# Scatters released by the slots, and layer 0's experts ahead of the last batch's norm

## The edit

GpSimd's scatters wait for a new semaphore that part 5 raises, and no longer for part 7. In layer 0, part 8 of the first set moves by one row of the attention, the second set's parts 4 and 5 leave the attention and stand right after it, and the first three tiles are staged after them; the last batch's norm and logits, the second set's parts 6 to 8 and all of the third set's routing go between the tiles of the first five quads. In layer 1 the first set's parts 6 and 7 leave the attention and follow the last batch's norm; the third set is routed up to its slots ahead of the first tile, the tile lists of the second and third sets are made in the first two quads, and the third set is scattered in halves: one right behind the second set's, one after the second tile's output. SyncE's loads of layer 0 are reordered to match. The layer 0 results get a buffer of their own, so that layer 1's attention no longer waits for the last of their stores; `erow` (experts' embeddings) lies in a part of W1 to make room.

```diff
...
 
-ROUTE_AT = [[[(4, 2), (4, 2), (4, 3), (5, 0), (5, 3), (5, 3), (6, 0), (6, 0), (6, 1)],
-             [(6, 2), (6, 2), (6, 3), (7, 0), (7, 3), (7, 3)]],
-            [[(5, 2), (5, 2), (5, 3), (6, 0), (6, 3), (7, 0), (7, 0), (7, 0)],
+ROUTE_AT = [[[(4, 2), (4, 2), (4, 3), (5, 0), (5, 3), (5, 3), (6, 0), (6, 1), (6, 1)],
+             [(6, 2), (6, 2), (6, 3), (7, 0)]],
+            [[(5, 2), (5, 2), (5, 3), (6, 0), (6, 3), (6, 3)],
              [(7, 2), (7, 2), (7, 3), (7, 3)]]]
...
-        yt = probT[:, :, :, :].rearrange("p u j d -> p (u j) d")
+        yt = [sb("yt", [P, 4, D]), probT[:, :, :, :].rearrange("p u j d -> p (u j) d")]
...
         gap_ready, gap_exp = sem("gap_ready"), sem("gap_exp")
+        slot_ready = sem("slot_ready")
         scat = [[sem(f"scat_{L}_{g}") for g in range(3)] for L in (0, 1)]
...
             fetch0(0, stores=0)
+            fetch0(1, stores=1)
             keep(0, NB - 1)
-            fetch0(1, stores=1)
             with sp.Fori(2, 4, 1) as q:
                 fetch0(q)
             routed(0, 1)
             fetch0(4)
+            fetch0(5)
             sp.wait_ge(route_done, 3)
             pad_tails(0, slice(0, 4))
-            fetch0(5)
+            fetch0(6)
             pad_tails(0, slice(4, 8))
-            fetch0(6)
             fetch0(7)
             routed(0, LAST)
             fetch0(8)
+            fetch0(9)
 
             sp.wait_ge(rows_ready, 2)
             sp.dma_start(mod_d[1], crow[:, :, :].rearrange("b m d -> b (m d)")).then_inc(mod_out[1], 16)
-            fetch0(9)
+            fetch0(10)
             sp.wait_ge(mod_out[1], 16)
             for k in range(MOD_PARTS):
                 load_mods_part(k)
-                fetch0(10 + k)
-            with sp.Fori(10 + MOD_PARTS, ALL[0] // 4, 1) as q:
+                fetch0(11 + k)
+            with sp.Fori(11 + MOD_PARTS, ALL[0] // 4, 1) as q:
                 fetch0(q)
...
                     ranks(1, 1)
-                post_tr(L, NB - 1)
-                router(L, NB - 1, NB)
-                pe.wait_ge(route_done, 3 * L + 1)
+                    post_tr(1, NB - 1)
+                    router(1, NB - 1, NB)
+                    pe.wait_ge(rank_read, 5)
+                    ranks(1, LAST)
                 x_tr(L, 0, 0)
                 x_tr(L, 0, 1)
                 up(L, 0, 0)
-
-                def last_ranks():
-                    pe.wait_ge(rank_read, 3 * L + 2)
-                    ranks(L, LAST)
-
-                quad(L, 0)
-                quad(L, 1, [lambda: None, last_ranks])
+                pe.wait_ge(route_done, 3 * L + 1)
+
                 if L == 1:
+                    quad(1, 0)
+                    quad(1, 1)
                     pe.wait_ge(route_done, 5)
...
                     return
-                quad(0, 2)
+                def last_post():
+                    pe.wait_ge(xT_ready[0], BIAS + 7)
+                    post_tr(0, NB - 1)
+                    pe.wait_ge(hT2_ready[0], BIAS + NB)
+
+                quad(0, 0)
+                quad(0, 1, [last_post, lambda: router(0, NB - 1, NB)])
+                quad(0, 2, [lambda: None, lambda: None, lambda: None, lambda: ranks(0, LAST)])
                 quad(0, 3)
+                pe.wait_ge(route_done, 2)
+                quad(0, 4)
                 pe.wait_ge(rank_read, 3)
-                pe.wait_ge(route_done, 2)
                 for q, part in enumerate((lambda: setup_products(1), lambda: setup_mods(1), lambda: setup_rest(1))):
-                    quad(0, 4 + q)
+                    quad(0, 5 + q)
                     part()
                 Q = NQ - HELD - 2
-                quad(0, 7)
                 pe.wait_ge(route_done, 3)
...
                 if part == 0:
-                    pool.wait_ge(route_done, 3 * L + s + 1)
+                    pool.wait_ge(slot_ready, 3 * L + s + 1)
                     for u in (0, 1):
...
                     scatter(0, 2)
+                else:
+                    scatter(1, 2, 0, 2)
                 if L == 0:
...
                 rows_out(t)
-                if t in (7, 9):
-                    scatter(1, LAST, (t - 7) // 2, 2)
+                if t == 1:
+                    scatter(1, LAST, 1, 2)
 
...
             def prob_out(L, n):
-                if L == 1 and n == 0:
-                    for h in (0, 1):
-                        act.wait_ge(st[0][h], 16 + 16 * (ALL[0] // 4))
                 act.wait_ge(pt_mm[L], BIAS + n + 1)
...
                     setup(1)
-                post(L, NB - 1)
-                if L == 0:
-                    squares(NB - 1)
-                act.wait_ge(route_done, 3 * L + 1)
+                if L == 1:
+                    post(1, NB - 1)
                 x_out(L, 0, 0)
                 x_out(L, 0, 1)
+                act.wait_ge(route_done, 3 * L + 1)
                 quad(L, 0)
...
                     return
-                quad(0, 1, [lambda: top2_exp(2)])
+                quad(0, 1, [lambda: post(0, NB - 1), lambda: squares(NB - 1)])
                 quad(0, 2)
-                quad(0, 3)
+                quad(0, 3, [lambda: top2_exp(2)])
                 act.wait_ge(route_done, 2)
...
                     link(v.tensor_reduce(slotf[:, cols], tot[:, 0:N].rearrange("p (e c) -> p c e", e=E), AX.X, ALU.add))
-                    link(v.tensor_copy(slot[L][:, cols], slotf[:, cols]))
+                    v.tensor_copy(slot[L][:, cols], slotf[:, cols]).then_inc(slot_ready, 1)
                 elif part == 6:
...
                     body(L, b)
-                if L == 1:
-                    attn_out(NB * J - 1)
-                if L == 0:
-                    moe_input(0, NB - 2, (1,))
-                router_out(L, NB - 2)
-                if L == 0:
-                    y_out(NB - 1)
-                ln2_stats(L, NB - 1)
-                deviations(L, NB, True, False, L == 0)
-                moe_input(L, NB - 1)
                 dve.wait_ge(in_moe[L], 16 * in_moe_all[L])
                 if L == 1:
                     dve.wait_ge(b2_in, 16)
                 if L == 1:
-                    for part in (4, 5, 6, 7):
-                        route(1, 1, part)
+                    attn_out(NB * J - 1)
+                    ln2_stats(1, NB - 1)
+                    deviations(1, NB, True, False, False)
+                    router_out(1, NB - 2)
+                    moe_input(1, NB - 1)
+                    route(1, 0, 6)
+                    route(1, 0, 7)
+                    route(1, 1, 4)
+                    route(1, 1, 5)
                     router_out(1, NB - 1)
-                    route(1, 2, 0)
-                    route(1, 2, 1)
-                    quad(1, 0, [lambda: route(1, 2, 2), lambda: route(1, 2, 3)])
-                    quad(1, 1, [lambda: None, lambda: None, lambda: route(1, 2, 4), lambda: route(1, 2, 5)])
-                    quad(1, 2, [lambda: route(1, 2, 6), lambda: route(1, 2, 7)])
-                    for q in range(3, NQ):
+                    for part in (1, 2, 3, 4, 5):
+                        route(1, 2, part)
+                    quad(1, 0, [lambda: route(1, 1, 6), lambda: route(1, 1, 7)])
+                    quad(1, 1, [lambda: route(1, 2, 6), lambda: route(1, 2, 7)])
+                    for q in range(2, NQ):
                         quad(1, q)
                     return
-                for part in (6, 7, 8):
-                    route(0, 1, part)
-                router_out(0, NB - 1)
-                route(0, 2, 0)
-                route(0, 2, 1)
+                moe_input(0, NB - 2, (1,))
+                route(0, 1, 4)
+                route(0, 1, 5)
                 dve.wait_ge(w1_all, 32)
                 head = experts(DVE, 0, 0, 3)
                 for r in range(3):
                     stage(r, head[r])
-                quad(0, 0, [lambda: route(0, 2, 2), lambda: route(0, 2, 3)])
-                quad(0, 1, [lambda: None, lambda: None, lambda: route(0, 2, 4), lambda: route(0, 2, 5)])
-                quad(0, 2, [lambda: route(0, 2, 6), lambda: None, lambda: route(0, 2, 7), lambda: route(0, 2, 8)])
-                quad(0, 3)
-                quad(0, 4, [lambda: silu(1)])
-                quad(0, 5, [lambda: products_out(1)])
-                quad(0, 6, [lambda: mod_columns(1), lambda: mod_rows(1, 0), lambda: mod_rows(1, 1)])
-                quad(0, 7, [lambda: rest_out(1)])
-                quad(0, 8, [lambda: output_rows(0), lambda: output_rows(1), lambda: None, lambda: output_rows(2)])
-                quad(0, 9, [lambda: None, lambda: output_rows(3), lambda: None, lambda: output_rows(4)])
-                with dve.Fori(10, NQ - HELD - 1, 1) as q:
+                router_out(0, NB - 2)
+                quad(0, 0, [lambda: (y_out(NB - 1), ln2_stats(0, NB - 1)), lambda: deviations(0, NB, True, False, True),
+                            lambda: moe_input(0, NB - 1), lambda: route(0, 1, 8)])
```

(21 more changed lines are left out.)

## The program it belongs to

```python
mod = (silu(c) @ wmod).reshape(8, 6, 1, -1)            # per layer
sa, ca, ga, sb, cb, gb = (mod[:, k] for k in range(6)) # ga, gb kept at least 0.25 from zero
x = x + ga * attention(layernorm(x) * (1 + ca) + sa)
x = x + gb * experts(layernorm(x) * (1 + cb) + sb)
...
# layer 0: 8 experts of hidden width 512, GELU. Of the 7 experts with the best raw logits, the two with
# the best normalised logit plus bonus are taken, weighted by a softmax of their two scores.
# layer 1: the one expert with the best logit, ReLU; the other seven add what they give for a zero input.
```

## The kernel as it stood

| What | Value |
|---|---|
| median of 3 runs | 616.2 us (613.69 to 619.05) |
| the profiled execution, its own time | 617.23 us |
| its span in the trace | 615.5 us |
| TensorE matmul busy | 483.0 us (78%) |
| VectorE busy | 389.5 us (63%) |
| ScalarE busy | 318.4 us (52%) |
| GpSimd busy | 250.6 us (41%) |
| chain that ended last | TensorE 41%, VectorE 30%, issue 10%, DMA 9%, GpSimd 5% |

### Profiler output for the unedited kernel

The page is one execution under the profiler, slowest core; times in us unless marked ns, Lnnn a source line. Parts: engine busy times, 40 slices in busy tenths (PEclk is TensorE's granted clock), DMA queues, the critical chain, the costliest instruction groups (busy, mean ns, idle before and its releaser), DMA issues.

```text
span 615.5 us, 12986 instructions
## 1 busy us (share of the span) xinstructions
PE 483.0 (78%) x3333; PEld 411.7 (67%) x3334; DVE 389.5 (63%) x1495; ACT 318.4 (52%) x983; POOL 250.6 (41%) x289
## 2 busy tenths in 40 slices
PE   3789996885348799999999696999995449729993
PEld 1357875665338799989969654677775348729982
DVE  6658889888564763584237953999979725704441
ACT  1266774653127466666637454677663116506661
POOL 5031111057254057610543475575211764354452
PEclk9989998998558999999999986999998559959998
DMA  6098400012112134333423137121001468776870
GB/s 181 17 348 285 145 19 18 2 47 70 59 61 74 44 112 134 86 109 91 120 72 83 39 97 170 35 60 46 18 19 37 164 235 280 253 220 215 264 226 11
DMA packets 68943, 70.28 MB, mean 114 GB/s; under 512 B 7964, under 2 KB 56055, under 8 KB 68884
## 3 DMA queue, kind: packets, MB, share of 16 engines
q1 hardware_dynamic: 61460, 52.77, 28.3%
q0 software_dynamic: 7424, 16.81, 8.5%
HBM read 43.79 MB, written 22.08 MB: 107 GB/s over the span
## 4 chain that ended last, share of the span: by engine, by line
PE 41%; DVE 30%; issue 10%; DMA 9%; POOL 5%; ACT 2%; SPq 1%; DVEq 1%; POOLq 0%; ACTq 0%
PE ps_s L701 11%; PE ps_o L708 10%; PE ps_s L589 5%; PE ps_o L605 4%; DMA W1all<-xs_scratch 4%; POOL xs_scratch L880 3%; DVE stats L1260 2%; DVE negm L1327 2%; DVE acc L1359 2%; DMA out_dram<-probT,W1all 2%; PE ps_s L595 2%; DMA yg<-ys_scratch,yslot 2%; PE ps_a L690 2%; PE ps_b L615 2%; DVE newton L1176 1%
## 5 line engine op out<-in xcount | busy, mean ns | idle before, releaser
L1084 ACT ACTIVATE V<-ps_s,b1T 128x128 f32<-128x128 f32 x448 | 128.2, 369 | 78.5 <-PE ps_s L701 78.5
L880 POOL DMA_INDIRECT xs_scratch<-R,slot x96 | 94.0, 980 | 134.3 <-DVE eid L1492 106.9
L701 PE MATMUL ps_s<-xT,W 128*128 128x128 f32 x896 | 126.5, 287 | 15.7 <-DVE W L1579 15.1
L708 PE MATMUL ps_o<-W,V 128*128 x896 | 122.4, 281 | 7.8 <-ACT V L1084 5.8
L701 PEld LDWEIGHTS ps_s<-xT,W 128*128 128x128 f32 x896 | 115.3, 201 | 19.1 <-DVE W L1579 15.0
L708 PEld LDWEIGHTS ps_o<-W,V 128*128 128x128 f32 x896 | 112.5, 197 | 9.3 <-issue 9.3
L605 PEld LDWEIGHTS ps_o<-V,probT 128*128 128x128 f32 x512 | 70.7, 202 | 35.2 <-issue 31.1
L891 POOL DMA_INDIRECT yg<-ys_scratch,yslot x64 | 63.1, 986 | 65.7 <-DMA ys_scratch<-probT 33.3
L605 PE MATMUL ps_o<-V,probT 128*128 128x128 f32 x512 | 71.7, 286 | 6.8 <-DVE R L1339 4.4
L589 PE MATMUL ps_s<-hT,gT 128*128 128x512 f32 x128 | 68.1, 620 | 5.7 <-ACT gT L968 5.7
L1567 DVE TENSOR_TENSOR probT<-ps_o,B 128x128 f32<-128x128 f32 x72 | 20.9, 290 | 73.9 <-PE ps_o L708 69.3
(11 more groups left out here) (231 smaller groups left out, 727.7 us busy)
## 6 DMA issues: line engine op xcount, KB each, us to landing
W<-in_L_ffn_W_dram SPq DMA_DIRECT2D x40, 256.0 KB, 3.8
W1all<-xs_scratch SPq DMA_DIRECT2D x40, 192.5 KB, 3.7
prob<-xs_scratch SPq DMA_DIRECT2D x72, 64.0 KB
ys_scratch<-probT SPq DMA_DIRECT2D x36, 128.0 KB, 1.8
R<-Hc SPq DMA_DIRECT2D x16, 256.0 KB, 2.8
R<-in_L_attn_q_dram SPq DMA_DIRECT2D x8, 256.0 KB, 4.2
W1all<-in_L_ffn_W_dram SPq DMA_DIRECT2D x2, 1024.0 KB, 7.4
R<-mod_scratch SPq DMA_DIRECT2D x8, 256.0 KB, 12.0
```

What stands on the lines that cost most here:

```text
L701: last = mm(ps_s[:, r % 2, c * P:(c + 1) * P], W1[:, r, c * P:(c + 1) * P], xT[:, r % 2, :], start=True, stop=True)
L708: last = mm(ps_o[:, r % 2, 0:D], hTm[:, r % 2, c, :], W2[L][:, bass.ds(e, 1), c, :].rearrange("p a d -> p (a d)"), start=(c == 0), stop=(c ...
L880: g.indirect_dma_start(out=xs_d[L], out_offset=bass.IndirectOffsetOnAxis(ap=slot[L][:, COL[L][s] + c:COL[L][s] + c + 1], axis=0), in_=R[:, ...
L1084: last = fn(hTm[:, r % 2, c, :], ps_s[:, r % 2, c * P:(c + 1) * P], ACT.Gelu if L == 0 else ACT.Relu, bias=b1T[L][:, bass.ds(e * HC + c, 1)])
```

## On the chip

| What | Before | After |
|---|---|---|
| median | 616.59 us (613.69 to 619.05, 4 runs) | 596.63 us (595.85 to 597.26, 4 runs) |
| span of the profiled execution | 615.5 us | 594.8 us |
| TensorE matmul busy | 483.0 us (78%) | 473.6 us (80%) |
| VectorE busy | 389.5 us | 388.2 us |
| GpSimd busy | 250.6 us | 253.0 us |

The account below looks back on a forecast made before the run. The prediction took the kernel as bound by the hand-over from attention to experts, where TensorE stands while VectorE routes and GpSimd scatters. It summed 12 + 6 + 11 = 29 us, so 616 becomes 587 us, range 576 to 600.

Parts of the forecast that it names:

- Layer 0's start: Layer 0, hand-over to experts: W1 staging moved ahead ends near 157 us, first expert matmul near 161 us, 19 us earlier.
- Layer 0's net gain of 12 us: Layer 0, tile 20's up matmuls: near 220 us instead of 231.95 us, as VectorE's added routing keeps part of the lead.
- Layer 1's start, 6 us: Layer 1, start of experts: 6 us earlier, as scatters wait for slots (about 5 us sooner) and routing moves (2 us).
- The third set, 11 us: Layer 1, TensorE's 13.51 us wait for third-set rows: early routing and scattering land them near 515 us, gaining 11 us.

## Review

### Why the prediction was right in its direction and range, and wrong in one term

**The main cause.** The 20 us come from filling the two hand-overs from attention to experts. With layer 1's part put back the kernel took 604.46 us beside 615.96 us before (ratio 0.9803, 0.9741 to 0.9865), so some 12 us are layer 0's; the other 8 us are layer 1's, of which 6.5 us are its experts' earlier start. Of the 29 us forecast (12 for layer 0, 6 for layer 1's start, 11 for its third set of batches) the 11 did not come, and the time lies inside the range of 576 to 600 us only because the range was wide enough for that.

**Layer 0's start: right.** The forecast had the first expert matmul near 161 us instead of 180.20 us; it came at 160.89 us. Staging of the first W1 tiles followed the second set's slots at once, and a stretch in which TensorE had stood became work. In the window of 150 to 180 us, before and after (window, length, then busy time of each engine with its instructions, granted clock, DMA share, GB/s):

```profile
150.00:180.00 30.00, 8.89 (x36) 7.06 (x34) 20.35 (x91) 4.64 (x22) 11.88 (x13) 0.54 0.19 59
```

```profile
150.00:180.00 30.00, 21.07 (x157) 19.33 (x156) 16.96 (x70) 15.02 (x59) 17.49 (x18) 0.89 0.30 91
```

TensorE (first pair) does 157 instructions there instead of 36, and its granted clock is 0.89 instead of 0.54: the kernel before started its experts at the lower level of 1.2 GHz after standing (granted clock 0.50 from 180 to 184 us, 2.08 us for a tile's up matmuls), the one after is back at 2.4 GHz with its second tile (granted clock 1.00 from 163 to 166 us, 1.06 us).

**Layer 0's net gain of 12 us: right as a sum by luck, as two errors cancel.** The forecast let VectorE's added routing keep it busy to 221 us and put the up matmuls of tile 20 there, 12 us ahead. VectorE's estimate was good: its last piece of routing ended at 219.2 us. But tile 20 was up at 213.90 us, 18.1 us ahead, because its W1 was copied at 211.96 us, ahead of the last long chain (the third set's tile list, 212.29 to 217.09 us). That chain held up the next tile, and 15.4 us were left by the 14th quad of four tiles. Then 3.6 us were lost at a place that the forecast did not look at. In layer 1's first batch ScalarE waits for gathered rows, in the kernel before

```profile
373.69 0.83 ACT L1039 ACTIVATE acc<-yg,weight 128x128 f32<-128x128 f32 x2 [8.76 <-DMA yg<-ys_scratch,yslot]
```

and after

```profile
360.48 0.40 ACT L1045 ACTIVATE acc<-yg,weight 128x128 f32<-128x128 f32 x1 [11.13 <-DMA yg<-ys_scratch,yslot]
362.40 0.40 ACT L1045 ACTIVATE acc<-yg,weight 128x128 f32<-128x128 f32 x1 [1.53 <-DMA yg<-ys_scratch,yslot]
```

12.7 us instead of 8.8 us. In both, eight loads of gate rows (256 KB each) are in flight beside these gathers; that they are the reason, and why it cost more this time, was not tried.

**Layer 1's start, 6 us: right.** Released by the slots and no longer by the tile list, the first scatters began at 454.44 us instead of 473.84 us, and the lead grew from 12.5 us in the attention's last batch to 19.0 us at the transpose of tile 0.

**The third set, 11 us: wrong, and this is the step that failed.** Tile 16 is the first whose load waits for the scatters of layer 1's third set. The forecast took TensorE's 13.51 us wait before it to be the scatters' and expected their early landing to give back 11 us, the rest being allowed for output writes that queue behind the scatters. (Those scatters had not stood behind output writes alone: GpSimd was through with the eighth at 525.87 us and then stood 6.96 us for the tile list.) GpSimd did end the scatters early (504.3 us, where the forecast had the rows land near 515 us), but the lead at tile 16 was 18.7 us, no more than the 19.0 us at tile 0. Two waits took the place of the 13.51 us. TensorE waited 8.31 us for tile 16, whose load now stood behind the eight padding stores, which fill the last tile of each expert's queue: SyncE began to issue these at 518.1 us, behind the loads of tiles 12 to 15, and the last landed at 528.3 us. In the kernel before they had been hidden inside the wait for the scatters. And 6.24 us went at tiles 8 to 10, where there had been no wait before: their places in the ring of eight came free late because the output writes queued behind the early scatters, and those behind a store of the last batch's rows (4.57 us).

That the early scatter gains nothing like 11 us by itself is shown by taking it back alone, with the set still routed early: 597.59 us beside 596.63 us, the same within the intervals, with only 0.57 us of waits at tiles 8 to 10 and 11.35 us before tile 16. That the padding stores are what took its place is shown by moving them: eight loads further up SyncE's queue, the wait moves to tile 12 (8.46 us) and the kernel takes 599.39 us, no gain; into SyncE's idle time behind the loads of tile 7, tile 16 waits no longer and the kernel takes 590.47 us (ratio 0.9551, 0.951 to 0.9592), 6 us of the missing 11 by the medians.

**What stays open.** The padding stores cost SyncE about 5 us of issuing, and a load issued behind them lands late: with them eight loads further up, tile 12's load took 6.14 us, where tile 16's, issued after they had landed, took 2.50 us in the changed kernel. Placed early, they are still paid (tile 8 waits 8.72 us), only beside a wait that was there. What the third set would gain without any padding stores was not tried, nor whether the early padding stores would gain as much with the third set scattered late: in the run that took the early scatter back, the last scatter took 7.57 us to land just behind those stores, where it took 2.74 us before the change. Layer 0's edits (the scatters released by the slots, the earlier staging, the separate buffer for its results) were not tried one by one; no lead is gained between the 14th quad and layer 1's first batch, where the buffer would act. With the padding stores early, storing the last batch's rows early too gave nothing more (591.93 us, 589.22 to 594.48), and by itself it gave a step too small to be told (594.11 us, ratio 0.9659, 0.9593 to 0.9725).

### What to carry to other kernels

A long wait for one transfer hides everything else that has to be done before the same point. Before a forecast takes such a wait away, list what the waiting queue still issues and waits for ahead of that load, with the time of each, and count only down to the next one. A lead gained early is also worth following to the end row by row: here the sum of layer 0 came out right although the lead at tile 20 was put 6 us too low and a loss of 3.6 us further on was not seen.

### What the runs showed of the hardware

Eight plain stores of 192.5 KB from one SBUF tile (the padding rows) are not free for the queue that issues them: they took SyncE 4.5 to 5.9 us to issue in these runs, 0.56 to 0.74 us each, and landed 4.5 us after issue in the median of the changed kernel. On such issues the Trainium skill, DMA: Bandwidth & Descriptors, "Issuing engines are not separate DMA queues", says that the time to initiate a DMA is usually small relative to the DMA itself. For one store of the changed kernel the trace agrees, a seventh of its landing (5.08 us for eight, beside 4.5 us); eight in a row took the queue somewhat longer than one store takes to land.

A load behind stores on one queue comes late. With the padding stores eight loads further up, tile 12's load of 192.5 KB, issued 2 us after the last of them, landed in 6.14 us; a load of the same size issued when they had landed (tile 16 in the changed kernel) took 2.50 us. With the stores in SyncE's idle time an output write from another queue, GpSimd's, was slow as well, 6.62 us instead of under 2.8 us. The Trainium skill, DMA: Bandwidth & Descriptors, "Issuing engines are not separate DMA queues", says that DMAs of different issuing engines run on the same 16 engines and interleave. The trace agrees: another queue was no shelter from the padding traffic here.
